# Unread bf16 products on TensorE between the last aggregate and the token transposes

### What is the reference?

```python
x = x + jnp.tanh(g_xattn[0]) * autocorrelation_attention(layernorm(x), ctx, ctx)
x = x + jnp.tanh(g_ffn[0]) * ffn(layernorm(x), rmsnorm_weight, Wg, Wu, Wd)

def ffn(hidden_states, ...):                      # D = 1024, I = 2752
    x = x * jax.lax.rsqrt(jnp.mean(x * x, axis=-1, keepdims=True) + EPS)
    x = x * rmsnorm_weight
    q, s = _quant_act(x)                          # whole numbers, -127 to 127, a scale for each token
    Wgq, wsg = _quant_w(Wg)                       # the same, a scale for each row
    Wuq, wsu = _quant_w(Wu)
    gate = jnp.einsum('td,id->ti', q, Wgq) * s * wsg.T
    up = jnp.einsum('td,id->ti', q, Wuq) * s * wsu.T
    h = jax.nn.silu(gate) * up
    q2, s2 = _quant_act(h)
    Wdq, wsd = _quant_w(Wd)
    return jnp.einsum('ti,di->td', q2, Wdq) * s2 * wsd.T
```

### Which lines change?

Eight bursts of matmuls are added to TensorE's program, each behind a wait for an event of VectorE. Every matmul multiplies a widened weight tile that is already there (128x128 bf16) by 256 columns of another, and writes the bank that the first gate product later starts afresh. Nothing reads what they write.

```diff
             aggregate(1, 0)
             aggregate(1, 1)
             weights(Q_AFTER)
+
+            def unread_weights(n):
+
+                for _ in range(n):
+                    pe.matmul(use("gu", 0)[:, 0:L], wT[:, 0, 0, 0, :], wT[:, 0, 0, 0:2, :], start=True, stop=True)
+
+            for released, n in (((stats2_done, 2 * NT - 1), 10), ((centred_done, 1), 10), ((token_max_done, 1), 12),
+                                ((stats2_done, 2 * NT), 10), ((centred_done, 2), 10), ((rstd2_sq_done, 1), 12),
+                                ((token_max_done, 2), 10), ((round_scale_done, 1), 16)):
+                pe.wait_ge(*released)
+                unread_weights(n)
             pe.wait_ge(set_up, 2)
             dst = slot("q", 0)
             for t in range(NT):
```

### What did one profiled run look like?

One profiled execution on the slowest core, in us unless ns is written; L12 is line 12 of the kernel. 1 busy time (PEld: TensorE's weight loads), 2 busy tenths in 40 slices (PEclk: granted clock), 3 DMA queues, 4 the chain that ended last, 5 costly groups with the idle time before them and its releaser, 6 DMA issues.

```text
span 186.6 us, 2931 instructions; the slowest of 8 cores (183.9 to 186.6 us)
## 1 busy us (share of the span) xinstructions
PE 151.6 (81%) x1061; PEld 106.4 (57%) x1061; DVE 154.9 (83%) x244; ACT 110.4 (59%) x143; POOL 115.5 (62%) x109
## 2 busy tenths in 40 slices
PE   0395699479999985996049999999999876999994
PEld 0132465055844532442037998998777754789893
DVE  0268999999999499988699879999998789999353
ACT  2036246674515479203059799999479698737660
POOL 1010896019997029999919979999977705058800
PEclk9997898857988999988855999999999999999999
DMA  5899999592970499999996960887999800000132
GB/s 144 239 328 294 377 337 242 155 302 86 316 218 2 120 289 297 316 337 341 351 364 220 382 220 0 281 327 224 338 312 303 337 0 4 0 4 28 32 112 58
DMA packets 8781, 40.29 MB, mean 216 GB/s; under 512 B 1346, under 2 KB 3522, under 8 KB 5056
## 3 DMA queue, kind: packets, MB, share of 16 engines
q1 hardware_dynamic: 8768, 40.11, 66.0%
HBM read 37.49 MB, written 1.05 MB: 207 GB/s over the span
## 4 chain that ended last, share of the span: by engine, by line
PE 39%; DVE 36%; POOL 8%; issue 7%; ACT 5%; DMA 3%; DVEq 0%; POOLq 0%
DVE am L841 16%; PE work L1390 11%; PE work L1346 7%; POOL stage L571 5%; PE work L1226 3%; DMA region<-in_ctx 3%; PE work L1273 3%; DVE region L1067 3%; PE work L1282 2%; PE slots L1208 2%; PE work L1285 2%; PE work L1289 2%; PE work L1257 2%; DVE region L1138 2%; DVE region L1094 2%
## 5 line engine op out<-in xcount | busy, mean ns | idle before, releaser
L660 ACT ACTIVATE wT<-slots 128x2048 bf16<-128x2048 int8 (+1 forms) x22 | 40.1, 1863 | 15.0 <-PE slots L1208 15.0
L841 DVE TENSOR_REDUCE am<-raw 128x2 f32<-128x2050 f32 (+1 forms) x19 | 46.2, 2431 | 1.0 <-DVE region L894 0.2
L571 POOL TENSOR_SCALAR stage<-raw,rw 128x1024 int8<-128x1024 f32 x30 | 34.0, 1151 | 20.4 <-DVE rw L864 20.3
L1346 PE MATMUL work<-region,wT 128*128 128x256 bf16 (+1 forms) x352 | 42.1, 278 | 1.1 <-ACT region L801 1.1
L1346 PEld LDWEIGHTS work<-region,wT 128*128 128x128 bf16 (+1 forms) x352 | 34.8, 100 | 6.7 <-ACT region L801 1.9
L1226 PE MATMUL work<-region,const 128*128 128x512 f32 x28 | 18.2, 806 | 9.8 <-DVE region L885 9.8
L1390 PE MATMUL work<-region 128*128 128x128 bf16 x352 | 24.0, 220 | 1.3 <-ACT region L814 1.3
L841 DVE TENSOR_REDUCE am<-region 128x2 f32<-128x2050 f32 (+2 forms) x10 | 23.9, 2390 | 0.1
L1390 PEld LDWEIGHTS work<-region 128*128 128x128 bf16 x352 | 20.6, 98 | 4.7 <-ACT region L814 2.3
L709 ACT ACTIVATE region<-work 128x512 f32<-128x512 f32 x18 | 10.5, 595 | 19.0 <-PE work L1226 13.6
L1208 PE MATMUL slots<-ident,stage 128*128 128x128 f32 x86 | 14.8, 296 | 4.3 <-POOL stage L571 4.3
(11 more groups left out here) (122 smaller groups left out, 244.8 us busy)
## 6 DMA issues: line engine op xcount, KB each, us to landing
raw<-in_wgu SPq DMA_DIRECT2D x15, 1024.0 KB, 9.6
raw<-in_wd SPq DMA_DIRECT2D x5, 1376.0 KB, 10.2
region<-in_wgu SPq DMA_DIRECT2D x6, 1024.0 KB, 13.9
region<-in_wd SPq DMA_DIRECT2D x3, 1376.0 KB, 9.5
region<-in_ctx SPq DMA_DIRECT2D x2, 512.0 KB, 8.0
xl<-in_x SPq DMA_DIRECT2D x2, 512.0 KB, 8.4
region<-region SPq DMA_DIRECT2D x4, 256.0 KB, 4.4
out<-xl SPq DMA_DIRECT2D x7, 128.0 KB, 1.8
```

The costliest lines, as they stand in the source:

```text
L571: pool.tensor_scalar(to[:, g * D:(g + 1) * D], raw_gu(u)[:, g, :], rw[:, u, g:g + 1], QMAX, ALU.mult, ALU.mult).then_inc(rounded_by_pool, 1)
L660: act.activation(wT[:, u % WT_SLOTS].rearrange("p g (b e) n -> p (g b) e n", e=QUAD)[:, 0:blocks], slot_bytes(at, 0, blocks), ACT.Copy).th ...
L841: dve.tensor_reduce(am[:, u, 0:n], src, AX_X, ALU.max, apply_absolute_value=True).then_inc(row_max_done, 1)
L1346: mm = pe.matmul(bank[0:n, g * L:(g + 1) * L], w, qT[:, k, :], start=(k == 0), stop=(k == NK - 1))
```

### How fast was the old version?

| | |
|---|---|
| time, median of 3 runs | 188.16 us (188.07 to 188.91) |
| the profiled execution's own time | 188.64 us |
| its span, slowest core (core 1) | 186.6 us |
| spans of the 8 cores | 183.9 to 186.6 us |
| PE / DVE / ACT / POOL busy | 81% / 83% / 59% / 62% |
| mean granted clock of the 8 cores | 0.905 to 0.928 |

### What did the forecast say?

It took the chain of waits to run through TensorE's first gate products into VectorE's first two gate multiplications, where VectorE idles 2.06 us, the most to be won. Sum: 188.16 - 1.45 = 186.7 us, range 185.8 to 188.3.

### Faster or slower?

The edit hardly moved the run time (+0.43%).

The kernel became slightly slower: median 189.49 us (20 runs) against 188.75 us (20 runs), ratio 1.0043, 95% interval 1.0022 to 1.0064. The profiled execution has a span of 187.7 us on its slowest core (core 3), and 183.7 to 187.7 us over the cores; before it was 183.9 to 186.6.

A forecast was written before the change was run, and what follows sets the result against it.

The forecast's parts named there:

- The hole: TensorE's 8.89 us of idle between its last aggregate work near 86.9 us and the token transposes at 95.80; clock falls to 0.50.
- the whole: All 90 added products, at 0.109 us each: 9.8 us, from 86.9 to about 96.7 us.
- the strongest way to slower: Added products run at 0.81, take 12.1 us, to 99.0; kernel about 189.3 us; chance of slower 0.10.
- the likeliest case: Added products run at full clock, end about 96.7 us, 0.9 us behind the tokens' first rounding; kernel 186.7 us.
- The second gate multiplication comes 1.4 us earlier: VectorE's second gate multiplication, after four products with weight transposes between, comes about 1.4 us earlier; nothing is added behind it.
- My sum: Whole kernel: 188.16 - 1.45 = 186.7 us.

### Why was the prediction wrong?

I forecast 186.7 us, 1.45 us faster, with a chance of 0.66 for faster by over 0.5%, 0.24 for a change within 0.5% and 0.10 for slower; the kernel took 189.49 us against 188.75, 0.43% slower. (I had summed from the 188.16 us of three runs; over 20 the kernel before took 188.75, so 0.6 of the 2.8 us between forecast and time lie there.) In this stretch ScalarE rounds the two token tiles, TensorE transposes them, ScalarE widens them, and the gate products and VectorE's gate multiplications follow. The main cause: on the chip of the measured times the 90 products outlast the rounding of the tokens, and TensorE starts the real token transposes late. On the slowest core the products ran from 87.70 to 99.20 us while both token tiles were ready at 96.27.

- **The hole lets the clock fall, and the first real products pay for it.** Right, on seven of eight cores. Before, TensorE idled 7.4 to 9.1 us, the clock was at 0.50 (1.2 GHz) when it resumed, and from the widening of the tokens to the second gate multiplication the cores took 10.65 to 12.00 us, mean 11.44; the core with 10.65 had its clock back just before its first gate product. After, all take 10.65. The Trainium skill, "TensorE: Matmul & The Clock Gate", Part 1, gives 1.2 GHz as the gate's idle level; the 0.50 rows of this trace agree.
- **A product takes 0.109 us, so the whole lasts 9.8 us.** This is the term that failed. They took 11.32 us on the slowest core, 0.126 us each, since its granted clock stayed at 0.81 from 84 to 96 us. On cores 0 and 1, with the longest lead but 0.81 until 93 us, the widening came 1.0 and 1.2 us later than before; on two cores with the same lead and a clock of 0.93 to 1.00 it came no later. I had seen 0.81 in the row of the stretch ahead and priced it as the strongest way to slower, at 12.1 us of products and 1.1 us more for the kernel (0.74 came), but gave slower a chance of 0.10 and costed the likeliest case at the 1.00 of the gate products 20 us later, not at the 0.81 of the work just ahead. The same section of the Trainium skill describes a peak-current limiter that takes a whole die to 13/16 of the clock when three of its cores run dense matmuls, and holds that while the load lasts. 13/16 is 0.8125, and the rows at 0.81 agree with that level, on all eight cores from 84 to 87 us. They do not agree with the rest: under the same products four cores left 0.81 between 87 and 89 us, two near 94 and two only after 96, and with the same program on another chip all eight were granted 1.00 in this stretch. What brings the level was not tried, nor whether the products prolong it; in the kernel before, the slowest core was granted 0.89 from 87 to 90 us, with TensorE idle.
- **The products start at 86.9 us, 7.6 us ahead of the rounding.** I read this from one core, and the other cores of the same trace already differed: 6.1 to 7.8 us, three of them 6.1 to 6.5. In the changed kernel it is 6.2 to 8.0 us, and the two cores with the longest late start (widening 5.6 us after the rounding begins, 2.97 before) have 6.4 and 6.6 us. A core with 6.2 us and a clock near 1.00 from 87 us on had 4.4. The time of the kernel is that of its slowest core, so the worst pair of lead and clock counts.
- **The token transposes are off the critical path up to the end of the rounding.** Right, and behind that point nothing hides a delay. With no products, and TensorE made to wait until 4.95 us after the rounding begins, the cores whose clock was not held down had spans of 186.63 us against 183.63 in the mean, 3.0 us later.
- **The second gate multiplication comes 1.4 us earlier and all of it reaches the end.** Both halves were too large. On the two cores of the measured chip that lost nothing in front of the widening, the interval from the start of the rounding to this multiplication is 13.63 and 13.62 us, against 14.41 in the mean before: 0.8 us. With 45 products, which do not delay the transposes, it is 13.36 to 13.61 us on ten cores of other chips whose clock was not held down, mean 13.44. Two multiplications later 0.50 us is left (22.40 us from the start of the rounding against 22.90), since VectorE now waits there for GpSimd's rounding of weights. With 45 products the spans of undisturbed cores (mean clock above 0.9) are 0.43 and 0.36 us shorter on two chips, with standard errors of about 0.14 on each difference; on a third, with few such spans (12 against 14), they are 0.13 longer with an error of 0.36. My sum compared with core 1, one of the slowest to warm up, and stopped at the second multiplication.

So the balance on the measured chip is: 1.27 us lost in the mean (2.7 on the worst cores) in front of the widening, 0.80 us won behind it. With 45 products the loss is gone and the gain stays on the undisturbed cores of other chips; in front of the widening a core there with 0.81 throughout and a lead of 6.15 us lost nothing either. That 45 would be faster on the chip of the measured times is likely from this but was not measured: no whole execution of it ran with all cores undisturbed.

### What carries over to other kernels?

Keeping TensorE's clock up with work that nobody reads is worth only what the cold stretch costs on the critical path, here 0.8 us at the next stage and about 0.4 at the end, so the filling must never outlast the wait that it fills. Size it for the lowest granted clock in the rows nearby and for the core with the least time to spare, and put few products behind the last events: the clock need only be up when the real work arrives, and a gap in the middle did no harm here, though the clock fell in it. Events that are already past when the engine reaches them separate nothing; their bursts are one block.

### What did the runs show of the hardware?

- The clock was granted three levels in this stretch: 1.00, 0.81 and 0.50. A 128x128 by 256 product took 0.126 us in the mean of 90 that began at 0.81 and ended at 1.00. With 45 products and a gap ahead, 13 took 2.85 us (0.22 us each), on a core whose clock was 0.52 in the mean of that stretch. At 1.00 it is 0.109 (16 in 1.75 us), half of that.
- With 45 products the clock of one core was at 0.50 from 90 to 93 us, after TensorE had been busy 1.08 of the 3 us from 87 to 90, and at 0.95 in the mean of 93 to 96, when it had been busy 2.81 of the 3 us ahead.
- Cores that run the same program leave 0.81 at different times: with 90 products, the cores of one die had 0.92 to 0.97 from 87 to 90 us, while all four of the other were still at 0.81.
- The same kernel with 90 products was granted 0.81 on one chip and 1.00 on another in the same stretch, and its interval was 13.6 to 16.3 us on the one and 13.4 to 13.6 on the other, where the lead was longer too. A change whose gain lies in the clock needs the clock beside each timing.
